# Cross-attention on one core: value products of a head in six runs instead of seven

**Trace summary.** One profiled execution on the slowest core, in us unless ns is written; L12 is line 12 of the kernel. 1 busy time (PEld: TensorE's weight loads), 2 busy tenths in 40 slices (PEclk: granted clock), 3 DMA queues, 4 the chain that ended last, 5 costly groups with the idle time before them and its releaser, 6 DMA issues. The chain is left out here.

```text
span 1437.4 us, 19679 instructions
## 1 busy us (share of the span) xinstructions
PE 1383.6 (96%) x7340; PEld 911.0 (63%) x7340; DVE 859.0 (60%) x1356; ACT 704.5 (49%) x1277; POOL 796.1 (55%) x268
## 2 busy tenths in 40 slices
PE   7999999999999999999999999999999986979899
PEld 6678888888755555555555555555555533767587
DVE  5333434343478877787787778778877404356432
ACT  4222222222256666676666667666766763421211
POOL 4000000000059999999899999899999945221332
PEclk9999999999999999999999999999999998989999
DMA  7386675757558888878888788878886645110120
GB/s 265 110 255 192 191 216 175 240 168 224 168 159 208 183 217 188 212 179 208 204 189 204 186 199 191 212 180 210 189 211 165 147 88 180 59 60 2 35 83 30
DMA packets 110707, 243.66 MB, mean 170 GB/s; under 512 B 18017, under 2 KB 51041, under 8 KB 95138
## 3 DMA queue, kind: packets, MB, share of 16 engines
q1 hardware_dynamic: 99250, 159.74, 37.5%
q0 software_dynamic: 11376, 82.84, 25.9%
HBM read 99.39 MB, written 53.61 MB: 106 GB/s over the span
## 5 line engine op out<-in xcount | busy, mean ns | idle before, releaser
L732 DVE TENSOR_REDUCE parts<-pass 128x1 f32<-128x512 f32 x952 | 580.5, 681 | 146.2 <-PE pass L649 144.8
L772 POOL TENSOR_TENSOR pool_sum<-prob,pool_sum 128x2048 f32<-128x2048 f32 x123 | 573.9, 4666 | 22.9 <-ACT prob L804 14.0
L804 ACT ACTIVATE prob<-score 128x512 f32<-128x512 f32 x993 | 504.4, 620 | 161.2 <-PE score L664 161.0
L664 PE MATMUL score<-qs,keys 97*128 97x512 f32 x993 | 404.8, 411 | 2.9 <-PEq L85 2.5
L649 PE MATMUL pass<-keys,qs 96*128 96x512 f32 x952 | 379.9, 399 | 0.0
L664 PEld LDWEIGHTS score<-qs,keys 97*128 97x128 f32 x993 | 187.6, 189 | 149.4 <-issue 91.6
L677 PE MATMUL out_ps<-prob,vh 128*32 128x512 f32 x2048 | 242.9, 598 | 3.7 <-ACT prob L804 3.7
L754 POOL DMA_DIRECT2D dma_sum<-prob x16 | 9.7, 603 | 390.1 <-ACT prob L804 390.1
L649 PEld LDWEIGHTS pass<-keys,qs 96*128 96x128 f32 x952 | 181.5, 191 | 37.3 <-issue 7.2
L244 ACT ACTIVATE khi<-proj,bk_sb 128x512 fp32r<-128x512 f32 x64 | 44.1, 690 | 218.3 <-PE proj L394 218.3
L677 PEld LDWEIGHTS out_ps<-prob,vh 128*32 128x32 f32 x2048 | 55.1, 109 | 125.1 <-issue 94.8
(11 more groups left out here) (199 smaller groups left out, 1360.6 us busy)
## 6 DMA issues: line engine op xcount, KB each, us to landing
dma_sum<-prob POOLq DMA_DIRECT2D x79, 1024.0 KB, 9.6
keys<-keys_high SPq DMA_DIRECT2D x112, 256.0 KB, 5.4
keys_high<-khi SPq DMA_DIRECT2D x16, 1024.0 KB, 4.4
keys_low<-klo SPq DMA_DIRECT2D x16, 1024.0 KB, 7.8
values<-o_part SPq DMA_DIRECT2D x16, 1024.0 KB, 8.7
vh<-values SPq DMA_DIRECT2D x32, 512.0 KB, 6.8
o_part<-in_ctxT SPq DMA_DIRECT2D x15, 1024.0 KB, 10.8
keys<-keys_low SPq DMA_DIRECT2D x56, 256.0 KB, 6.0
```

The costliest lines, as they stand in the source:

```text
L664: pe.matmul(score_bank(h, k)[:, :], keys[0:KM, u, k * P:(k + 1) * P], qs[0:KM, h % 3, :], start=True, stop=True).then_inc(score_ready, 1)
L732: dve.tensor_reduce(parts[:, n % C, n // C:n // C + 1], pass1[n % UNIT_BANKS][:, :], AX.X, ALU.max).then_inc(part_done, 1)
L772: pool.tensor_tensor(total, four(q), total, ALU.add).then_inc(pool_added, 1)
L804: act.activation(prob[:, k % SLOTS, :], score_bank(h, k)[:, :], ACT.Exp, scale=1.0 / math.sqrt(HD)).then_inc(exp_done, 1)
```

**Starting point.**

- median of 3 runs: 1441.51 us (1437.69 to 1441.74)
- the profiled execution: 1439.1 us, span 1437.4 us
- mean granted TensorE clock: 0.985
- TensorE matmuls busy: 1383.6 us, 96% of the span
- VectorE, ScalarE, GpSimd busy: 60%, 49%, 55% of the span
- 400 to 1200 us: TensorE, VectorE, ScalarE, GpSimd busy: 784.64, 589.24, 538.22, 709.56 us of 800

**Reference program.**

```python
q = (layernorm(x) @ Wq + bq)   # 512 x 512, 16 heads of 32
k = ctx @ Wk + bk              # 8192 x 512
v = ctx @ Wv + bv              # 8192 x 512
scores = einsum('bhqd,bhkd->bhqk', q, k) / sqrt(32)
attn = softmax(scores, axis=-1)
out = einsum('bhqk,bhkd->bhqd', attn, v)
```

**Change tried.** The dictionary names, for a step, the quads whose value products follow it. Seven runs a head (the six below and the one of step 3) become six, of two or three quads each. The last sums of the head before move with the run from step 12 to step 14; the bank that they use follows from `DEN_AT`. The number of products of each kind stays.

```diff
-BURSTS = {12: (0, 1), 21: (2, 3), 30: (4, 5, 6), 40: (7, 8), 49: (9, 10), 58: (11, 12, 13)}
+BURSTS = {14: (0, 1), 24: (2, 3, 4), 35: (5, 6, 7), 46: (8, 9, 10), 58: (11, 12, 13)}
 TAIL_AT, TAIL = 3, (14, 15)
-DEN_AT = 12
+DEN_AT = 14
```

**After the run.** Run time went up by 2.7%.

The changed kernel takes 1480.85 us (median of 4 runs, 1476.31 to 1489.83) against 1441.62 us before: ratio 1.0274, interval [1.0245, 1.0303]. It is slower as forecast, but by 39 us where 9 were forecast, and lies outside the range.

The account below looks back on a forecast made before the run. TensorE was taken to set the time. Per head 1.06 us added, 0.32 saved, perhaps 0.1 less waiting for sums: 0.65 us worse, about 10 us in 15 heads, giving 1450.5 us, range 1444 to 1457.

Parts of the forecast that it names:

- what goes away is one run of value products per head: On TensorE, one run's fixed cost of 0.32 us is saved once in 16 heads, about 5 us; all quads still computed.
- what it moves: Longer stretches of steps between runs make TensorE wait for VectorE: 0.26 us in eleven steps, 0.40 in twelve; 1.06 us a head added.
- the premise of the sum: Where the change acts, TensorE sets the time almost without a break; only the distance to engines emptying its banks matters.
- The rival in the forecast: VectorE catches up in the longer runs, waits don't grow, saved runs remain: about 1437 us; faster given 0.08.

**Why the prediction was wrong.**

The forecast had the direction and the smaller cause, and missed the larger.

**The main cause.** Each head ends by sending a row of 512 maxima to the next head by DMA, behind three key loads of 256 KB that wait for the 48th score. Before, the loads started 7.7 us ahead of the row, because a run of value products at step 49 lay between, and the last of them landed 0.2 to 1.8 us before the row was issued. With that run at 46 they start 6.0 us ahead, and they now start behind a 1 MB accumulating DMA of GpSimd (it sums the exponentials) that used to start behind them. They take 11.3 us to land instead of 6.3 us, and the last one lands 2.4 to 6.1 us after the row is issued. The row then lands in 4.4 us instead of 2.5 us, the first score of the next head waits 1.4 us for it (18.5 us in 13 heads), and behind the wait TensorE's granted clock falls to its 1.2 GHz level (41 us in all, none before; at half the clock that is about 20 us more, an estimate). With the row issued ahead of these loads, and nothing else changed, the kernel took 1456.47 us in place of 1480.85 us; with the run at 49 again, six runs kept, 1457.62 us; and the old kernel with its loads released three scores later, seven runs kept, took 1514.13 us. That the loads ahead of the row cost the time is shown by these runs. How much of it is the shorter lead and how much the accumulating DMA ahead of the loads wasn't separated by a run. By the medians of the traces the last load's landing moved 6.8 us later beside the row's issue: 1.7 us by the lead, 5.1 us by the longer time to land.

**Step "what goes away is one run of value products per head", 0.32 us a head: right as far as it goes.** It was read from a run's neighbours in the trace; the 0.1 us more that the forecast took off for less waiting for the sums of the exponentials had no row behind it. That wait was seen in 3 heads before, 0.6 us in all, and in none after.

**Step "what it moves", the waits for VectorE: right in kind, too large.** VectorE needs 0.61 us for a step and TensorE 0.47 us, and the four banks hide this for about nine steps. The waits forecast for stretches of 11 and 12 steps were 0.26 and 0.40 us; by the stretches measured (5.54 and 6.13 us, less 4.41 us for nine steps and 0.47 us for each more) they are 0.19 and 0.31 us. Together with the saved run the forecast was 0.65 us a head worse; the head outside the wait for the row became 0.36 us longer. With the wait for the row removed altogether (the row ahead of the loads, and the accumulating DMA of one quad left out) the kernel took 1448.14 us, 7 us above before: about the size of the forecast.

**The step that failed is the premise of the sum**, that where the change acts only the distance to the engines that empty TensorE's banks matters. The sum took the longer stretches as the only thing that moves and put the wait for the row at nothing; that wait and the clock behind it came to 2.94 us of the 3.30 us that a head lost. Moving runs also moves every transfer that a score releases, against every transfer that follows the maxima and against GpSimd's. The trace of before showed the margin: the score that waits for the row came with almost no wait (0.2 us in all heads), and the last load landed as little as 0.2 us before the row was issued. That margin was lost, and it cost more than everything that was summed.

**The rival in the forecast** (VectorE catches up, 1437 us) did not come. That VectorE's lag causes the loss is ruled out: with maxima over 448 of 512 columns the stretches shrank by 0.2 to 0.3 us each and the kernel still took 1482.13 us, since the loads then led by only 5.4 us. And with the run at 49 again VectorE's lag stayed (a head outside the wait for the row took 43.12 us, as in the changed kernel) while the wait went in 11 of 13 heads.

**A second, smaller cause.** Where the loads were already out of the row's way, the next accumulating DMA still held the row up by 6 us in one or two heads of an execution. The row goes in four parts; in these heads its last one or two parts were issued 0.3 to 1.1 us behind the start of that DMA, and landed 7.7 to 8.3 us later, within 0.7 us after it had landed. Leaving that DMA out took the kernel with the row first from 1456.47 to 1448.14 us. Leaving it out of the changed kernel with nothing else, 1471.73 us, left most of the loss.

The Trainium skill, page DMA: Bandwidth & Descriptors, section Queues, rings and completion order, says that a DMA engine takes the descriptors of one ring in their order, and takes turns between the rings of different queues, a whole packet of descriptors at each turn. The traces agree with the first: the row landed in 2.0 us with the loads behind it on the same queue, and in 4.4 us with the loads ahead, its last part 0.7 us or more after the last load in every head. As to the second, with the loads issued first both queues moved data side by side; with the accumulating DMA 1 us or more ahead, the loads' queue moved no load data for over 4 us, so a turn would have to hold most of that DMA, and no run here shows what a turn holds. Whether the order in the queue or the shared engines hold the row up isn't separated either; a row issued on another queue was not tried.

The Trainium skill, page TensorE: Matmul & The Clock Gate, section HAM oscillation — how this bites in real kernels, tells of waits for data that throttle the clock again and again within a kernel. Here the trace agrees: 0.50 behind 7 of the 13 waits for the row.

**What to carry to other kernels.**

When work is moved on the engine that sets the time, list the transfers that its instructions release, and how far ahead of the next small, urgent transfer each starts; a bulk load that just clears the way in the old trace is a margin to measure. Look also at which transfers of other engines start just ahead of it: here the loads took 6.3 us ahead of an accumulating DMA of 1 MB and 11.3 us behind its start. A small transfer that the critical engine needs goes ahead of bulk loads that have time, and a change of order of two DMA issues tests that cheaply. A wait on TensorE can cost as much again through the clock behind it: here 18.5 us of waits and some 41 us at half the clock.

**What was not expected of the hardware.**

A wait of 1.3 to 2.2 us in a stretch that was otherwise almost without a break was enough to take the granted clock to 0.50 for 3 to 7 us, but only after 7 of 13 waits: one head kept 1.00 behind a wait of 1.43 us, another fell behind 1.32 us. What decides it the runs don't show.

A DMA of 0.5 KB landed in 1.9 us at best and 8.3 us at worst, depending on what else was moving. The issue of the row's four together took 2.4 us in most heads and 3.8 us in the head with the long wait. The accumulating DMA didn't cause this: with it left out, the issue took 3.7 us in one head too. The slow issue put the last parts behind its start; why it was slow the runs don't show.

An accumulating DMA of 1 MB that has just begun on GpSimd's queue can keep out what SyncE issues next: three loads of 256 KB issued 1.0 to 2.5 us behind its start moved no data for 4.1 to 5.1 us.
